# Combine weights in the sorted rows, and adding gathers of the routed outputs

### What does this kernel compute?

```python
# x: 8 x 256 x 512 tokens (2048 in all), float32
x = x + xattn(layernorm(x))            # cross attention over 256 context rows, 54 kept per query
h = layernorm(x)
scores = softmax(h @ gate_w.T)         # 16 experts
topk_w, topk_ids = top_k(scores, 6)
topk_w = topk_w / (topk_w.sum(-1, keepdims=True) + 1e-20)
combine = einsum('tk,tke->te', topk_w, one_hot(topk_ids, 16))
for e in range(16):                    # inner size 352
    out += combine[:, e, None] * swiglu(h, w13[e], w2[e])
out += swiglu(h, sw13, sw2)            # shared expert, inner size 704
x = x + out
```

### What was edited?

The rows of `sorted_dram` grow from 512 to 528 numbers: the 16 combine weights of a token travel behind its row (`XW = D + EXPERTS`). VectorE copies the column of the block's expert out of each loaded block (`keep_weight`) and scales the block's output by it as it leaves PSUM. The gathers add straight into `acc`: gather k of all 16 tiles (the k-th expert of each token, in ascending order, which is at most expert 10 + k) is issued once expert 10 + k has been stored, so five of six rounds lie between the weight splits of the routed stage. The ring, `add_row` and the weights' table go. All 112 blocks of `y_dram` are filled with zeros, by 14 transfers of 8 blocks, two in each of the first seven iterations of attention; the two fills ahead of the routed stage go.

```diff
+            def fill_y(part):
+                rows = ROUTED // (2 * FILLS)
+                sp.dma_start(y_v[:, part * rows:(part + 1) * rows, :],
+                             zeros[:, 0:D].unsqueeze(1).broadcast_to([P, rows, D])).then_inc(y_filled, 16)
...
             def iteration(i):
...
+                if 0 <= i < FILLS:
+                    fill_y(2 * i)
+                    fill_y(2 * i + 1)
...
             for e in range(EXPERTS):
                 row = sp.value_load(pad_tab[0:1, e:e + 1], min_val=e * REGION, max_val=e * REGION + TOKENS)
                 sp.dma_start(sorted_dram[bass.ds(row, P), :], zeros).then_inc(padded, 16)
-            for half in range(2):
-                sp.dma_start(y_v[:, ROUTED - EXPERTS + half * 8:ROUTED - EXPERTS + half * 8 + 8, :],
-                             zeros.unsqueeze(1).broadcast_to([P, 8, D])).then_inc(padded, 16)
...
-            def load_sorted(n, j):
+            def load_sorted(n, j, first=False):
                 row = row_of(n)
-                sp.wait_ge(bx_mm, n - UNROLL + 1)
+                if first:
+                    sp.wait_ge(bx_mm, n - UNROLL + 1)
+                else:
+                    sp.wait_ge(weight_kept, n - (UNROLL + FIRST - 1))
...
-                    sp.wait_ge(row_added, (t + (1 - UNROLL)) * TOPK)
+                    sp.wait_ge(y_taken, used + (t + (1 - UNROLL)))
                     sp.dma_start(out_v[:, t - UNROLL, :], acc[:, t - UNROLL, :]).then_inc(out_stored, 16)
...
-                    kstep.did(dve.tensor_tensor(chosen[:, :, :, :], chosen[:, :, :, :],
-                                                comb[:, :, :].unsqueeze(2).broadcast_to([P, TPB, TOPK, EXPERTS]), ALU.mult))
...
-                    kstep.did(dve.tensor_reduce(wgt[:, b * 2:b * 2 + 2, :], chosen[:, :, :, :], AX.X, ALU.add))
...
-                dve.tensor_copy(ys[j % 2], ps_y[j % 2]).then_inc(y_taken, 1)
+                dve.wait_ge(weight_kept, n - (FIRST - 1))
+                dve.tensor_scalar(ys[j % 2], ps_y[j % 2], weight[:, j:j + 1], None, ALU.mult).then_inc(y_taken, 1)
+
+            def keep_weight(n, j):
+
+                expert = dve.value_load(ready_tab[0:1, bass.ds(n, 1)], min_val=READY + 1, max_val=READY + EXPERTS)
+                dve.wait_ge(bx_hi, n + 1)
+                dve.wait_ge(y_taken, n - UNROLL + 1)
+                dve.tensor_copy(weight[:, j:j + 1], xb[j][:, bass.ds(expert + (D - READY - 1), 1)]).then_inc(weight_kept, 1)
+
+            def add_last_tile(n, t):
+                dve.wait_ge(gathered[t], 16 * TOPK)
+                add_tile(n, t, t)
...
+            def gather(k):
+                for t in range(TILES):
+                    if k:
+                        pool.wait_ge(gathered[t], 16 * k)
+                    step.alone()
+                    pool.indirect_dma_start(acc[:, t, :], None, y_dram[:, :],
+                                            bass.IndirectOffsetOnAxis(rows_y[:, t, k:k + 1], 0), compute_op=ALU.add)\
+                        .then_inc(gathered[t], 16)
+
+            def expert_stored(e):
+                pairs = pool.value_load(pair_tab[0:1, e:e + 1], min_val=1, max_val=ROUTED // 2)
+                for j in range(2):
+                    pool.wait_ge(y_stored[j], pairs * 16)
+
+            for n in range(13, SETS):
                 done = pool.value_load(end_tab[0:1, n - 4:n - 3], min_val=FIRST + 1, max_val=FIRST + ROUTED)
                 pool.wait_ge(down_mm, done)
                 split_into(n, n % SLOTS * SLOT)
-                if n == 16:
+                if n < EXPERTS:
+                    load_weights(w13_v, w2_v, n)
+                elif n == EXPERTS:
                     load_weights(sw13_v, sw2_v, 1)
+                if n - 4 >= LAST_FIRST:
+                    expert_stored(n - 4)
+                    gather(n - 4 - LAST_FIRST)
+            expert_stored(EXPERTS - 2)
+            gather(TOPK - 2)
             used = load_used(pool)
             for j in range(2):
                 pool.wait_ge(y_stored[j], used * (16 // 2) - FIRST * (16 // 2))
...
+            gather(TOPK - 1)
```

More of the change, by code:

```diff
@@ L56 @@
 UNROLL = 4
+FILLS = BATCH - 1
 FIRST_ROUTED = FIRST // UNROLL
@@ L64 @@
 LAST_USES = BATCH // XN2S
-RING = 12
+XW = D + EXPERTS
+LAST_FIRST = EXPERTS - TOPK
 EPS = 1e-5
@@ L117, in xattn_moe @@
         region_rows = (EXPERTS * REGION_TILES + UNROLL) * P
-        sorted_dram = nc.dram_tensor("sorted_dram", [region_rows, D], F32, kind="Internal")
+        sorted_dram = nc.dram_tensor("sorted_dram", [region_rows, XW], F32, kind="Internal")
         y_dram = nc.dram_tensor("y_dram", [ROUTED * P, D], F32, kind="Internal")
@@ L126, in xattn_moe @@
         x2 = sb("x2", [P, KC, SEQ])
-        arena = sb("arena", [P, 4096])
-        tab = sb("tab", [P, (RING - WSET // D - 2) * D])
+        arena = sb("arena", [P, 4096 + 3 * TPB * EXPERTS])
+        zeros = sb("zeros", [P, XW])[:, :]
         def carve(tensor, at, *dims):
@@ L160, in xattn_moe @@
         xn, at = carve(arena, 0, TPB, D)
-        sc, at = carve(arena, at, TPB, SEQ)
+        sc, at = carve(arena, 2 * XW, TPB, SEQ)
         left, at = carve(arena, at, TPB, SEQ)
-        shifted, at = carve(arena, at, TPB, SEQ)
+        shifted, at = carve(arena, 4 * XW, TPB, SEQ)
         probs, at = carve(arena, at, TPB, SEQ)
-        xn2_last, at = carve(arena, at, TPB, D)
+        xn2_last, at = carve(arena, at, TPB, XW)
         raw_q, at = carve(raw, 0, KC, D)
@@ L189, in xattn_moe @@
         for j in range(UNROLL):
-            xb[j], at = carve(arena, at, D)
+            xb[j], at = carve(arena, at, XW)
         hid, at = carve(arena, at, HPAD)
@@ L195, in xattn_moe @@
             ys[j], at = carve(arena, at, D)
[L196 to L202, removed]
+        assert at <= 4096 + 3 * TPB * EXPERTS
+        xn2_all = sb("xn2_all", [P, XN2S - 1, TPB, XW])
+        rows_out = [xn2_all[:, s, :, :] for s in range(XN2S - 1)] + [xn2_last]
+        xn2 = [r[:, :, 0:D] for r in rows_out]
+        comb = [r[:, :, D:XW] for r in rows_out]
         pad_tab = sb("pad_tab", [1, EXPERTS], I32)
@@ L239, in xattn_moe @@
         sel = sb("sel", [P, TPB, EXPERTS], BF16)
-        comb = sb("comb", [P, TPB, EXPERTS])
         run = sb("run", [P, TPB, EXPERTS])
@@ L266, in xattn_moe @@
         rows_y = sb("rows_y", [P, TILES, TOPK], I32)
-        wgt = sb("wgt", [P, TILES, TOPK])
-        idx_now = [sb(f"idx_now{h}", [P, 2, TOPK], I32) for h in range(UNROLL // 2)]
+        weight = sb("weight", [P, UNROLL])
         slot_tab = sb("slot_tab", [1, BLOCKS], I32)
@@ L273, in xattn_moe @@
         end_tab = sb("end_tab", [1, EXPERTS], I32)
+        pair_tab = sb("pair_tab", [1, EXPERTS], I32)
         ps = stack.enter_context(nc.psum_tensor("ps", [P, 8, 512], F32))
@@ L395, in xattn_moe @@
         y_stored = [sem(f"y_stored{j}") for j in range(2)]
-        gathered = [sem(f"gathered{r}") for r in range(RING)]
-        row_added = sem("row_added")
+        weight_kept = sem("weight_kept")
+        y_filled = sem("y_filled")
+        gathered = [sem(f"gathered{t}") for t in range(TILES)]
         out_stored = sem("out_stored")
@@ L500, in _ @@
             load_down(stage[:, W13 - HALF_A:WSET - HALF_A], sw2_v, 0, set0_in[1])
+            sp.wait_ge(zeros_made, 1)
             for i in range(0, BATCH):
@@ L506, in load_block @@
                     sp.wait_ge(bx_mm, n - UNROLL + 1)
-                sp.dma_start(xb[j], src[:, tile, :]).then_inc(xb_in[j], 16)
+                sp.dma_start(xb[j][:, 0:D], src[:, tile, :]).then_inc(xb_in[j], 16)
             sp.wait_ge(xt_mm, TILES)
@@ L525, in _ @@
                 load_block(n, xn2_v, INSIDE * TPB + n, n % UNROLL)
-            sp.wait_ge(zeros_made, 1)
             sp.wait_ge(pads_ready, 1)
@@ L552, in _ @@
             sp.wait_ge(tables_ready, 1)
-            sp.wait_ge(padded, 16 * (EXPERTS + UNROLL - 1 + 2))
+            sp.wait_ge(padded, 16 * (EXPERTS + UNROLL - 1))
+            sp.wait_ge(y_filled, 16 * 2 * FILLS)
             for s in range(XN2S):
@@ L557, in _ @@
                 for j in range(UNROLL):
-                    load_sorted(g * UNROLL + j, j)
+                    load_sorted(g * UNROLL + j, j, first=True)
             def load_and_store(g):
@@ L573, in _ @@
                 n, m = used + j, used + (j - UNROLL)
-                load_block(n, xn2_v, j, j)
+                sp.wait_ge(weight_kept, used + (j - (UNROLL + FIRST - 1)))
+                load_block(n, xn2_v, j, j, free=False)
                 store_y(m, j)
@@ L579, in _ @@
                     load_block(used + t, xn2_v, t, j)
-                    sp.wait_ge(row_added, (t + (1 - UNROLL)) * TOPK)
+                    sp.wait_ge(y_taken, used + (t + (1 - UNROLL)))
                     sp.dma_start(out_v[:, t - UNROLL, :], acc[:, t - UNROLL, :]).then_inc(out_stored, 16)
             for t in range(TILES - UNROLL, TILES):
-                sp.wait_ge(row_added, (t + 1) * TOPK)
+                sp.wait_ge(y_taken, used + (t + 1))
```

(38 more changed lines are left out.)

### What does the profiler show before the change?

One profiled execution on the slowest core, in us unless ns is written; L12 is line 12 of the kernel. 1 busy time (PEld: TensorE's weight loads), 2 busy tenths in 40 slices (PEclk: granted clock), 3 DMA queues, 4 the chain that ended last, 5 costly groups with the idle time before them and its releaser, 6 DMA issues.

```text
span 1270.3 us, 24034 instructions
## 1 busy us (share of the span) xinstructions
PE 1144.5 (90%) x6862; PEld 1062.5 (84%) x6863; DVE 613.8 (48%) x1453; ACT 324.4 (26%) x603; POOL 534.4 (42%) x384
## 2 busy tenths in 40 slices
PE   5679988968938999999999999999999999997883
PEld 4579988857937999999999999999999999987772
DVE  4767776874632333333333333333333333347775
ACT  3434454323311222222122212222222212211110
POOL 3532445655646444341413422424434030047775
PEclk9899989977978999999999999999999999999996
DMA  7211224336794444244334324424442322247876
GB/s 283 84 51 51 89 82 146 133 149 239 266 349 162 145 142 151 79 146 142 118 116 142 132 93 151 150 75 143 151 151 72 144 83 83 77 140 241 252 244 181
DMA packets 73454, 185.06 MB, mean 146 GB/s; under 512 B 10320, under 2 KB 10320, under 8 KB 70848
## 3 DMA queue, kind: packets, MB, share of 16 engines
q1 hardware_dynamic: 52528, 101.70, 23.4%
q0 software_dynamic: 20880, 82.79, 19.1%
HBM read 113.41 MB, written 71.04 MB: 145 GB/s over the span
## 4 chain that ended last, share of the span: by engine, by line
PE 65%; DMA 5%; issue 4%; POOL 4%; DVE 3%; SPq 2%; ACT 0%; POOLq 0%; DVEq 0%; ACTq 0%
PE ps L760 34%; PE ps L783 18%; PE ps L748 4%; PE ps L770 3%; POOL raw L1836 2%; PE ps L668 2%; DMA tab<-y_dram,idx_now 1%; DMA x<-y_dram,idx_now 1%; DMA sorted_dram<-tab 1%; PE ps L652 1%; POOL x L1836 1%; DVE acc L1471 1%; SPq L529 1%; DMA raw<-y_dram,idx_now 1%; PE ps L707 1%
## 5 line engine op out<-in xcount | busy, mean ns | idle before, releaser
L760 PE MATMUL ps<-slots,tail 128*128 (+1 forms) x3168 | 544.5, 327 | 0.0
L760 PEld LDWEIGHTS ps<-slots,tail 128*128 128x128 f32 x3168 | 510.0, 190 | 0.0
L783 PE MATMUL ps<-slots,tail 128*128 (+1 forms) x1188 | 297.5, 395 | 10.7 <-DVE tail L1152 10.7
L783 PEld LDWEIGHTS ps<-slots,tail 128*128 128x128 f32 x1188 | 221.2, 190 | 50.4 <-DVE tail L1152 10.4
L1774 POOL CAST slots<-raw 128x4352 fp32r<-128x4352 f32 x16 | 61.2, 3825 | 397.3 <-PE ps L783 375.4
L934 ACT ACTIVATE tail<-ps 128x512 fp32r<-128x512 f32 (+2 forms) x280 | 142.9, 559 | 333.1 <-PE ps L748 306.1
L1448 DVE TENSOR_TENSOR arena<-arena,ps 128x352 f32<-128x352 f32 x132 | 68.7, 521 | 329.3 <-ACT arena L1024 329.3
L1152 DVE TENSOR_TENSOR tail<-ps,tail 128x512 fp32r<-128x512 f32 (+2 forms) x280 | 168.9, 638 | 83.6 <-ACT tail L934 83.5
L1024 ACT ACTIVATE arena<-ps 128x352 f32<-128x352 f32 x132 | 61.5, 466 | 421.6 <-PE ps L760 421.6
L1776 POOL TENSOR_TENSOR slots<-raw,slots 128x4352 fp32r<-128x4352 f32 x16 | 153.3, 9582 | 1.4
L1459 DVE COPY arena<-ps 128x512 f32<-128x512 f32 x108 | 74.7, 692 | 120.6 <-PE ps L783 120.6
(11 more groups left out here) (173 smaller groups left out, 918.9 us busy)
## 6 DMA issues: line engine op xcount, KB each, us to landing
arena<-sorted_dram SPq DMA_DIRECT2D x108, 256.0 KB, 2.6
y_dram<-arena SPq DMA_DIRECT2D x108, 256.0 KB, 2.0
raw<-w POOLq DMA_DIRECT2D x14, 1408.0 KB, 7.0
raw<-w POOLq DMA_DIRECT2D x28, 256.0 KB, 7.5
arena<-xn_dram SPq DMA_DIRECT2D x24, 256.0 KB, 4.3
sorted_dram<-tab SPq DMA_DIRECT2D x19, 256.0 KB, 3.0
acc<-x SPq DMA_DIRECT2D x8, 512.0 KB, 8.8
raw<-ctx_t SPq DMA_DIRECT2D x8, 512.0 KB, 3.5
```

The lines of the kernel that those rows point to most:

```text
L760: mm = pe.matmul(bank, a[:, c, :], slots[:, bass.ds(off + at, INNER)], start=c == 0 and part == 0 and w == 0, stop=c == KC - 1 and part == 1)
L783: mm = pe.matmul(ps_y[j % 2], a[:, c, :], slots[:, bass.ds(off + at, D)], start=c == 0 and part == 0 and w == 0, stop=c == HC - 1 and part ...
```

### What were the times without the change?

| | before |
|---|---|
| median of 3 runs | 1276.51 us |
| the profiled execution: time / span | 1271.94 us / 1270.3 us |
| mean granted TensorE clock | 0.952 |
| busy: PE / DVE / ACT / POOL | 1144.5 / 613.8 / 324.4 / 534.4 us |
| transfers by hardware queue / software queue | 101.70 / 82.79 MB |

### What was expected?

Gathers and their additions in the last stage were taken to bound the kernel. The sum was 1276.5 - 39 (last stage) - 10 (passage into the routed stage) = 1227.5 us, stated as 1228, within 1214 to 1246.

### Faster or slower?

The kernel now needs 4.3% less time.

| | before | after |
|---|---|---|
| median | 1275.7 us (4 runs) | 1221.18 us (4 runs, 1215.29 to 1222.39) |
| ratio after / before, 95% interval | | 0.9565 (0.9532 to 0.9598) |
| the profiled execution: time / span | 1271.94 / 1270.3 us | 1221.69 / 1220.1 us |
| mean granted TensorE clock | 0.952 | 0.968 |
| busy: PE / DVE / ACT / POOL | 1144.5 / 613.8 / 324.4 / 534.4 us | 1135.0 / 563.3 / 324.1 / 577.6 us |

A forecast was written before the change was run, and what follows sets the result against it.

The forecast's parts named there:

- The last stage: Last stage: gathers and their additions bound it; at 6.66 us per block the end comes at 1231.5, 39 us less.
- one remaining round would run ahead of the tiles: Last stage: the sixth round, at about 1.3 us between issues, stays ahead of tiles that come every 6.66 us.
- the gathers between splits fit in the two experts of slack: Routed stage: gathers issued between weight splits fit in two experts of slack; no time was charged for them.
- The passage into the routed stage: Before the first sorted block: without two 2 MB fills its zeros come 12 us earlier, of which 10 were taken.
- the scatter might end just behind: Passage into the routed stage: scatter or weights may end just behind the zeros, so 10 of 12 us were taken.
- Attention: Attention: two small VectorE operations per batch go, perhaps 2 us; 29 MB of fills behind context loads are charged 2 us.
- the strongest way to a slower kernel: Attention: the fills are not hidden and their 84 us fall on it, giving 1312 us; slower had a chance of 0.06.

### Why was the prediction right?

The kernel went from 1275.7 to 1221.2 us, where 1228 was forecast (1214 to 1246). The main cause is the last stage, the shared expert over 16 tiles. It took 154.5 us before, with TensorE held by the gathers, and 112.7 us after, at TensorE's own pace. That is 41.8 of the 50.2 us between the profiled spans.

**The last stage (forecast: 39 us less; measured: 41.8).** The step was that six rounds of gathers bound this stage, that a block takes TensorE 6.66 us, and that one remaining round would run ahead of the tiles. The first two parts came true: the groups of the first two tiles start at 1107.39 and 1114.05 us, which is 6.66 us. The third did but for the first tile, whose addition waited 3.7 us for its gather and put TensorE back by 0.2 us. With all six rounds behind the last store and adding transfers kept, the kernel took 1315.3 us, 94 us more than the changed one and 40 us more than before. So the gain lies in where the rounds are, not in having VectorE's additions done by the transfers; VectorE was busy for 9.3 of 50 us there, and GpSimd issued the 96 gathers 1.84 us apart over 180 us. With the five early rounds left out the last stage took 113.1 us: for that stage they are free. The sum was 3 us too cautious: from the first down product on I gave it 109.8 us, and it took 106.8, in part as the last store landed in 2.0 us and not 3.6.

**A step that missed: "the gathers between splits fit in the two experts of slack", taken as free (measured: the routed stage 6.1 us longer).** The weights were in time. But the forecast knew gathers only as plain ones, 1.3 us from issue to issue, and the adding ones take 1.85 (1.55 us busy on GpSimd in place of 0.96 for plain ones in the same place). They keep the DMA engines busy at 0.86 for 204 GB/s, and TensorE was idle for 5.0 of the 200 us from 880 us on. With the five rounds left out the routed stage took 727.9 us, and with plain transfers in their place (which overwrite and do not add) 728.0 us, against 733.4 with the adding ones. Two variants that keep the adding gathers there took 731.4 and 731.2 us, with TensorE idle for 2.0 and 2.6 of the same 200 us, so the cost is 3 to 6 us. By the medians the kernel with the five rounds left out was 3.5 us faster than the changed one and that with plain transfers 4.5 us, but the intervals of the ratios overlap, so it is the traces of the stage that show it. So the adding is what costs. Loads of sorted blocks that land late are not the way: they landed in a median of 4.8 us with plain transfers and of 5.5 with adding ones, when there are some 12. The trace names no releaser for the idle time, and the cause stays open. Slower reads of table entries by the sequencers would fit, and so would a slower turn of TensorE's loop, as 12 of the 14 idle times of 0.2 us or more that these three traces add stand ahead of the first block of a turn of four; neither was tested. The Trainium skill (DMA: Bandwidth & Descriptors, section "SWDGE vs HWDGE vs iDMA") says that accumulating during a transfer can only be issued from GpSimd; the kernel's 96 adding gathers all stand on GpSimd.

**The passage into the routed stage (forecast: 10 us less; measured: 14.5 up to the first sorted block's group).** I argued that two fills of 2 MB stood ahead of the zeros that the first sorted block waits for and cost 12 us, of which 10 would show because the scatter might end just behind. The mechanism was right, the fills were over-priced, and parts that the forecast did not have made up for it. Moving the two fills alone in the kernel before gave 6.5 us (ratio 0.9949, 0.993 to 0.9969) and took 7.4 us off TensorE's wait there. Putting them back in the changed kernel cost 5.0 us by the medians and added 8.5 us to that wait. The scatter's end bounds the passage as soon as the fills are gone: the chain then runs over its last transfer. In the changed kernel it comes 8.5 us earlier than in the kernel before, as the traces show. The last three batches' scatters began 5.2, 6.8 and 8.7 us earlier. Some 1.0 to 1.6 us per batch go with the copy of the indices on GpSimd, which the change takes out; most of the rest was there before the first of them, at the end of attention. I did not run that copy alone, so this share is argued from the traces and not shown.

**Attention (forecast: 2 us less for two VectorE operations, 2 more for the fills; measured: its last down product 3.4 us earlier in the profiled executions).** The fills are hidden, as forecast. With 5 instead of 14 of them the kernel took 1221.0 us, no different from 1221.2, so the strongest way to a slower kernel that I had named, 84 us of fills falling on attention, never came near. The 3.4 us are not settled: the clock granted from 260 to 300 us was 0.67 before and 0.74 after, in line with matrix groups that took 5.8 in place of 7.4 us, and the same point lay 3.1 us later in a profile of the kernel before that had only its fills moved. It lay at 355.2 to 359.0 us in all variants of the changed kernel and at 361.8 and 364.9 us in the two of the old one, so part of it is probably the change's.

That the sum came so near the result is in part luck: the 6.1 us that the routed stage lost and the forecast had at nothing are set off by 4.5 us more in the passage and 2.8 us more in the last stage.

### What carries over to other kernels?

When a stage is bound by a serial queue and the stage ahead leaves that queue idle, sort the work by when its inputs are final (here the k-th expert of each token is at most expert 10 + k) and issue it there. It is the placement that pays, and the same work left at the end can be worse than the old form. Price the moved work by its new kind of transfer and not by the old one's rows. Before crediting the removal of one wait, look for the next one to end: here transfers priced at 12 us gave 5 to 8, because the scatter stood right behind.

### What did the runs show of the hardware?

An adding gather of 256 KB took GpSimd 1.55 us where a plain one in the same place took 0.96 (1.05 in the kernel before, where they fill a ring). From 880 to 1080 us, where the five rounds lie, the DMA share was 0.86 at 204 GB/s with adding and 0.64 at 213 GB/s without. From 884 to 1090 us the software queue moved 26.4 MB in 12206 packets with adding and 27.5 MB in 7504 without. With all rounds in one stage, a share of 1.00 moved only 180 GB/s.

The groups of the changed kernel and of the one with plain transfers in five rounds; line, engine, operation, out<-in and count, then busy us and mean ns of one. The mean of the second is over 80 plain and 16 adding gathers, as the sixth round adds there too:

```profile
L1796 POOL DMA_INDIRECT acc<-y_dram,rows_y x96 | 148.8, 1550 | 68.6 <-DMA y_dram<-arena 37.8
```

```profile
L1796 POOL DMA_INDIRECT acc<-y_dram,rows_y x96 | 101.7, 1059 | 87.5 <-DMA y_dram<-arena 56.6 <-issue 30.9
```

Fourteen fills of 2 MB beside attention made the store of the normalized rows land in a median of 12.6 us where it took 5.1, and the scatter in 4.4 where it took 2.8, and neither moved the end. The same page of the Trainium skill (DMA: Bandwidth & Descriptors, section "SWDGE vs HWDGE vs iDMA") says that each transfer engine takes turns between the queues that are fed by software and by hardware; the two landing times, one of each kind of queue, agree with shared engines.
